# A convolution block with halo attention: the last two f pairs as half pairs in the loop, whole-image transposes and a strided read

**Profile.** One profiled execution on the slowest core, in us unless ns is written; L12 is line 12 of the kernel. 1 busy time (PEld: TensorE's weight loads), 2 busy tenths in 40 slices (PEclk: granted clock), 3 DMA queues, 4 the chain that ended last, 5 costly groups with the idle time before them and its releaser, 6 DMA issues.

```text
span 185.6 us, 5885 instructions
## 1 busy us (share of the span) xinstructions
PE 141.4 (76%) x2400; PEld 75.9 (41%) x2400; DVE 146.4 (79%) x340; ACT 106.9 (58%) x211; POOL 93.2 (50%) x139
## 2 busy tenths in 40 slices
PE   0001299595998999999939999949999889989340
PEld 0001223232363436555435656525665356543330
DVE  0097992988838155999999999996999999999930
ACT  2578377997942436744854674482574486345620
POOL 8900810905051853155148678529678527647360
PEclk9999999998799999999999999988999999999855
DMA  5999999999999975989962498991999998994956
GB/s 179 409 410 410 410 409 408 409 410 386 236 251 335 207 168 187 268 244 279 251 214 86 128 341 304 308 373 66 368 348 279 396 349 331 370 366 160 351 219 226
DMA packets 25050, 54.97 MB, mean 296 GB/s; under 512 B 2112, under 2 KB 15168, under 8 KB 23488
## 3 DMA queue, kind: packets, MB, share of 16 engines
q1 hardware_dynamic: 24608, 54.14, 86.6%
q10 hardware_dynamic: 416, 0.46, 0.8%
HBM read 32.80 MB, written 21.79 MB: 294 GB/s over the span
## 4 chain that ended last, share of the span: by engine, by line
PE 41%; DVE 29%; issue 15%; POOL 5%; DMA 4%; ACT 3%; DVEq 0%; ACTq 0%; POOLq 0%
PE pf L820 14%; PE pf L747 11%; PE pt L807 8%; DVE xs L662 6%; DVE reg L656 6%; DMA cw<-cw_t_dram 4%; DVE sm L524 4%; DVE reg L644 4%; DVE bs L671 4%; PE pt L747 2%; POOL sm L289 2%; PE px L845 2%; POOL fc L308 1%; ACT junkt L458 1%; PE pf L772 1%
## 5 line engine op out<-in xcount | busy, mean ns | idle before, releaser
L820 PE MATMUL pf<-reg,cst 128*128 128x512 f32 x128 | 60.7, 618 | 0.3 <-DVE xs L662 0.2
L458 ACT ACTIVATE junkt<-xs,sm 128x1024 bf16<-128x1024 f32 x31 | 35.6, 1149 | 43.6 <-DVE xs L662 43.5
L662 DVE SCALAR_TENSOR_TENSOR xs<-pf,cst,xs 128x1024 f32<-128x1024 f32 x31 | 38.4, 1264 | 2.1 <-PE pf L820 2.0
L410 ACT ACTIVATE wa<-xs 128x1024 bf16<-128x1024 f32 x28 | 29.3, 1053 | 10.1 <-DMA xs<-x_dram 10.1
L820 PEld LDWEIGHTS pf<-reg,cst 128*128 128x128 f32 x128 | 23.6, 195 | 26.8 <-issue 26.3
L321 POOL TENSOR_TENSOR pre<-cst,sv 128x512 f32<-128x512 f32 x15 | 15.8, 1057 | 29.8 <-ACT reg L435 15.6
L644 DVE STREAM_TRANSPOSE reg<-pt 128x512 f32<-128x512 f32 x32 | 22.4, 705 | 7.8 <-issue 5.0
L747 PE MATMUL pf<-xs,junkt 128*64 128x512 f32 x96 | 26.0, 688 | 0.0
L183 POOL TENSOR_TENSOR xs<-xs,sm 128x128 f32<-128x128 f32 x58 | 21.4, 400 | 8.9 <-ACT sm L442 8.9
L671 DVE TENSOR_REDUCE bs<-xs 128x9 f32<-128x576 f32 x32 | 23.2, 732 | 0.0
L656 DVE STREAM_TRANSPOSE reg<-reg 128x256 f32<-128x256 f32 x64 | 22.8, 414 | 0.6
(11 more groups left out here) (102 smaller groups left out, 133.8 us busy)
## 6 DMA issues: line engine op xcount, KB each, us to landing
xs<-x_dram SPq DMA_DIRECT2D x16, 1024.0 KB, 18.8
fc<-fd SPq DMA_DIRECT2D x48, 306.0 KB, 4.6
out_dram<-xs SPq DMA_DIRECT2D x8, 1024.0 KB, 5.4
out_dram<-xs SPq DMA_DIRECT2D x16, 256.0 KB, 4.7
out_dram<-xs SPq DMA_DIRECT2D x8, 512.0 KB, 3.6
fd<-own SPq DMA_DIRECT2D x20, 153.0 KB, 5.7
fd<-reg SPq DMA_DIRECT2D x12, 153.0 KB, 7.9
cst<-columns_dram ACTq DMA_DIRECT2D x1, 319.0 KB, 4.3
```

The lines of the kernel that those rows point to most:

```text
L410: act.activation(junkl[m % 2], plane(n, c), func, scale=scale, accum_out=dst).then_inc(s_xs, 1)
L458: act.activation(junk[m % 2], plane(n, c), ACT.Square, bias=nwb[:, c:c + 1], accum_out=accq[:, 1, m:m + 1]).then_inc(s_sq, 1)
L662: dve.scalar_tensor_tensor(out=plane(n, c), in0=pf[c][:, :], scalar=fb[:, c:c + 1], in1=plane(n, c), op0=ALU.add, op1=ALU.add, accum_out=r ...
L820: mm = pe.matmul(pf[c][:, h * HALF:(h + 1) * HALF], fw[:, 128 * c:128 * (c + 1)], y2[n % 2][:, h * HALF:(h + 1) * HALF], start=True, stop= ...
```

**Old kernel.**

- median of 3 runs: 189.89 us (189.62 to 194.96)
- the profiled execution's own time: 187.35 us
- its span in the profile: 185.6 us
- VectorE busy: 146.4 us, 79% of the span
- TensorE matmul busy: 141.4 us, 76%
- ScalarE, GpSimd busy: 106.9 us, 58%; 93.2 us, 50%
- mean DMA rate: 296 GB/s, 54.97 MB in all

**Computes.**

```python
N, C, H, W = 16, 256, 32, 32          # 16 images, 256 channels, 32 x 32 pixels, float32

# layer 0: x1 = x + L0(groupnorm(x))
f = relu(einsum('nchw,oc->nohw', x, cw) + conv_b)         # 64 channels, "f"
g = relu(einsum('nc,oc->no', x.mean((2, 3)), cw) + conv_b)
# g gives every image and channel its own 5x5 and dilated 3x3 kernel
y1 = depthwise(f, Wd, 5x5, pad 2) + adap_bias
y2 = depthwise(f, W2, 3x3, dilation 2, pad 2) + atrous_bias
out = einsum('nchw,oc->nohw', concatenate([y1, y2], 1), fuse_w) + fuse_b   # 128 -> 256

# layer 1: x2 = x1 + L1(groupnorm(x1)), L1 being the halo attention, 8x8 blocks, halo 4
mask = ones_inside > 0
sim = where(mask, -max, sim)          # only keys outside the image keep their logits
```

**Patch.** The f pairs 6 and 7 are computed as four half pairs of 512 pixels each (`f_half`), with a PSUM tile of half an image of their own, behind the taps of images 0, 2, 4 and 6 in TensorE's order; ScalarE stores each half with four shorter instructions (`store_half`), and the writes to DRAM stand at images 4 and 8. The taps of an image take one tile of a full image in PSUM, no longer three halves in turn. VectorE transposes them with one instruction of 1024 columns where two of 512 stood, and orders them with a second one of 1024 where four of 256 stood. This leaves the two pixel columns of a pair 16 elements apart: `y2` holds, in rows of 32, 16 even columns and then 16 odd ones, and the fusion's product reads it in pixel order by the pattern below. The sums over blocks of the second half of the channels stand one image earlier in VectorE's order, group products 0 to 2 stand behind the fusion of their iteration, and the fusion's bias is computed ahead of a copy of the scales. ScalarE's scratch output gets memory of its own.

```diff
+HALVES = (0, 2, 4, 6)
+CHECKS = (5, 9, 13, 15)
...
@@ vector
-            def transpose_half(n, t):
-                i = 2 * n + t
+            def transpose_taps(n):
                 dve.wait_ge(s_tap, n + 1)
...
-                dve.transpose(yt[:, t * HALF:(t + 1) * HALF], pt[i % 3]).then_inc(s_t1, 1)
+                dve.transpose(yt, pt12[:, :]).then_inc(s_t1, 1)
 
             def order_image(n):
-                dve.wait_ge(s_t1, 2 * n + 2)
+                dve.wait_ge(s_t1, n + 1)
...
                 src = yt.rearrange("p (s k q m) -> p k q s m", s=8, k=4, m=4)
-                dst = y2[n % 2].rearrange("p (k a r u s) -> p k r s a u", k=4, a=2, r=4, s=2)
-                for k in range(4):
-                    ins = dve.transpose(dst[:, k], src[:, k])
-                ins.then_inc(s_y2, 1)
+                dst = y2[n % 2].rearrange("p (k a q u) -> p k q a u", k=4, a=2, q=8)
+                dve.transpose(dst, src).then_inc(s_y2, 1)
...
             for n in range(N):
-                transpose_half(n, 0)
-                if n >= 2:
-                    block_sums(n - 2, 1)
-                transpose_half(n, 1)
+                transpose_taps(n)
                 order_image(n)
                 if n >= 1:
                     add(n - 1, 0)
                     add(n - 1, 1)
                     block_sums(n - 1, 0)
+                    if n < N - 1:
+                        block_sums(n - 1, 1)
@@ tensor
-            f_pair(6)
+
+            def f_half(i):
+                q, h = 6 + i // 2, i % 2
+                if i:
+                    pe.wait_ge(s_hev, i)
+                else:
+                    pe.wait_ge(s_wsc, BATCHES)
+                    pe.wait_ge(s_fb, 1)
+                for c in range(NC2):
+                    for m, parts in enumerate((LO, HI)):
+                        mm = pe.matmul(phalf[parts, :], wsc[1][:, c, 2 * (q - 6) + m, :],
+                                       plane(2 * q + m, c)[:, h * HALF:(h + 1) * HALF],
+                                       start=(c == 0), stop=(c == NC2 - 1))
+                mm.then_inc(s_hmm, 1)
...
             def taps(n):
...
-                    pe.wait_ge(s_fev, 6)
+                    pe.wait_ge(s_fev, 3)
                 else:
                     pe.wait_ge(s_w, n)
-                    pe.wait_ge(s_t1, 2 * n - 1)
+                    pe.wait_ge(s_t1, n)
...
-                                mm = pe.matmul(pt[(2 * n + t) % 3][32 * j:32 * j + 32, 128 * s:128 * s + 128],
+                                mm = pe.matmul(pt12[32 * j:32 * j + 32, t * HALF + 128 * s:t * HALF + 128 * s + 128],
...
             def fuse(n, c):
...
+                y = y2[n % 2].rearrange("p (r s u) -> p r u s", s=2, u=16)
                 for h in range(2):
                     mm = pe.matmul(pf[c][:, h * HALF:(h + 1) * HALF], fw[:, 128 * c:128 * (c + 1)],
-                                   y2[n % 2][:, h * HALF:(h + 1) * HALF], start=True, stop=True)
+                                   y[:, 16 * h:16 * h + 16], start=True, stop=True)
...
-            taps(0)
-            f_pair(7)
             for n in range(N):
-                if n:
-                    taps(n)
-                for k, when in ((0, 5), (1, 9), (2, 13), (3, 15)):
-                    if n == when:
-                        group_product(k)
-                    if n == when + 1:
-                        attention(k)
+                taps(n)
+                if n in HALVES:
+                    f_half(HALVES.index(n))
                 if n >= 1:
                     fuse(n - 1, 0)
+                    if n == CHECKS[3]:
+                        group_product(3)
                     fuse(n - 1, 1)
+                for k in range(3):
+                    if n == CHECKS[k]:
+                        group_product(k)
+                    if n == CHECKS[k] + 1:
+                        attention(k)
@@ scalar
             store_f(5)
-            store_f(6)
             taps(1)
-            store_f(7)
+            store_half(0)
             for n in range(1, N):
                 if n + 1 < N:
                     taps(n + 1)
+                if n in HALVES:
+                    store_half(HALVES.index(n))
@@ sync
-                if 1 <= n < 4:
-                    write_f(8 + 2 * n)
-                    write_f(9 + 2 * n)
+                if n in (1, 4, 8):
+                    first = {1: 10, 4: 12, 8: 14}[n]
+                    write_f(first)
+                    write_f(first + 1)
```

More of the change, by code:

```diff
@@ L89, in build @@
         wsc = [junkt[:, 512 * b:512 * (b + 1)].rearrange("p (c j m) -> p c j m", c=NC2, j=BATCH) for b in range(2)]
-        junk = [junkt[:, 512 * b:512 * (b + 1)].bitcast(BF16) for b in range(2)]
+        junks = sb("junks", [128, 1024])
+        junk = [junks[:, 512 * b:512 * (b + 1)].bitcast(BF16) for b in range(2)]
         junkl = [wa[:, 512 * b:512 * (b + 1)].bitcast(BF16) for b in range(2)]
@@ L138, in build @@
         pt0, pt12 = pb("pt0", HALF), pb("pt12", HW)
-        pt = [pt0[:, :], pt12[:, 0:HALF], pt12[:, HALF:HW]]
+        phalf = pt0[:, :]
         pf = [pb(f"pf{c}", HW) for c in range(NC2)]
-        fbank = [pf[0], pf[1], pt12, pf[0], pf[1], pt12, pf[1], pf[0]]
+        fbank = [pf[0], pf[1], pt12, pf[0], pf[1], pf[1]]
         px = pb("px", HALF)
@@ L158, in build @@
         s_fbias, s_fmm, s_fev = sem("f_bias_ready"), sem("f_products_done"), sem("f_stored")
+        s_hmm, s_hev = sem("f_half_products_done"), sem("f_half_stored")
         s_atm, s_at = sem("attention_product_done"), sem("attention_matrix_ready")
@@ L209, in write_f @@
             def write_f(n):
-                sp.wait_ge(s_fev, n // 2 + 1)
+                if n < 12:
+                    sp.wait_ge(s_fev, n // 2 + 1)
+                else:
+                    sp.wait_ge(s_hev, 2 * (n // 2 - 5))
                 for t in range(2):
@@ L376, in _ @@
                     taps(n + 2)
-                for k, when in ((0, 5), (1, 9), (2, 13), (3, 15)):
+                for k, when in enumerate(CHECKS):
                     if n == when:
@@ L424, in store_f, with store_half @@
                 ins.then_inc(s_fev, 1)
+            def store_half(i):
+                q, h = 6 + i // 2, i % 2
+                act.wait_ge(s_hmm, i + 1)
+                act.wait_ge(s_fbias, 2 * BATCHES)
+                bias = fbias[:, q - 4:q - 3]
+                src = phalf.rearrange("p (a b u s) -> p b s a u", b=4, u=16, s=2)
+                dst = slots[q].rearrange("p (h s k w) -> p h s k w", h=4, s=2, w=PITCH)
+                for col in range(2):
+                    act.activation(dst[:, 2:4, col, 4 * h:4 * h + 4, 1:17], src[:, 0:2, col], ACT.Relu, bias=bias)
+                    ins = act.activation(dst[:, 0:2, col, 4 * h + 1:4 * h + 5, 1:17], src[:, 2:4, col], ACT.Relu,
+                                         bias=bias)
+                ins.then_inc(s_hev, 1)
             def taps(n):
@@ L629, in _ @@
             dve.tensor_scalar(wchannel(0, 0), taps_of(0), mask2[:, 0:1], 0.0, ALU.mult, ALU.max).then_inc(s_w0, 1)
+            f_bias(3)
+            dve.tensor_tensor(fb, pt0[:, 96:96 + NC2], fb, ALU.add).then_inc(s_fb, 1)
             dve.wait_ge(s_smm, 2)
             dve.tensor_copy(sv[0:KROWS, 64:512], pf[0][0:KROWS, HALF + 64:HW]).then_inc(s_sv, 1)
-            f_bias(3)
-            dve.tensor_tensor(fb, pt[0][:, 96:96 + NC2], fb, ALU.add).then_inc(s_fb, 1)
             dve.wait_ge(s_fb, 1)
-            def transpose_half(n, t):
-                i = 2 * n + t
+            def transpose_taps(n):
                 dve.wait_ge(s_tap, n + 1)
@@ L738, in f_pair @@
                 pe.wait_ge(s_wsc, k + 1)
[L739 to L743, removed]
+                if q >= 3:
+                    pe.wait_ge(s_fev, q - 2 if q < 5 else q)
                 for h in halves:
@@ L766, in _ @@
             groups(3)
-            f_pair(5, (0,))
             pe.wait_ge(s_attw, 32)
@@ L774, in _ @@
             mm.then_inc(s_atm, 1)
+            f_pair(5, (0,))
             pe.wait_ge(s_gm, BATCHES)
@@ L814, in fuse @@
                     pe.wait_ge(s_y2, n + 1)
-                if n == 0:
-                    pe.wait_ge(s_fev, 2 * BATCHES - c)
+                if n == 0 and c == 0:
+                    pe.wait_ge(s_at, 1)
+                    pe.wait_ge(s_sv, 2)
+                elif n == 0:
+                    pe.wait_ge(s_fev, 6)
                 else:
                     pe.wait_ge(s_add, 2 * n - 1 + c)
+                y = y2[n % 2].rearrange("p (r s u) -> p r u s", s=2, u=16)
                 for h in range(2):
                     mm = pe.matmul(pf[c][:, h * HALF:(h + 1) * HALF], fw[:, 128 * c:128 * (c + 1)],
-                                   y2[n % 2][:, h * HALF:(h + 1) * HALF], start=True, stop=True)
+                                   y[:, 16 * h:16 * h + 16], start=True, stop=True)
                     if h == 0 and (n, c) == (N - 1, 1):
```

**After the run.** Change in run time: +3.4%.

| | before | after |
|---|---|---|
| median | 189.75 us (187.74 to 194.96, 4 runs) | 194.06 us (193.59 to 195.79, 4 runs) |
| ratio to before | | 1.034, 95% interval 1.028 to 1.041 |
| span of the profiled execution | 185.6 us | 192.2 us |
| VectorE busy | 146.4 us, 79% | 143.5 us, 75% |
| TensorE matmul busy | 141.4 us, 76% | 150.6 us, 78% |

The kernel became slower by 3.4%. (The medians of before vary between batches because some of its executions are disturbed; ratios compare undisturbed executions alone.)

What follows compares the result with a forecast made beforehand. The prediction took VectorE to bound the loop and TensorE the part ahead of it. Its terms, 5.6 + 5 - 1 + 1 - 1 = 9.6 us, took 189.9 to about 180.5 us, range 174 to 197.

Steps and rivals of the forecast that it cites:

- The step that failed: Loop: TensorE needs 2.03 us of taps and 3.70 us of fusion, 5.73 us an image, against VectorE's 6.57 us.
- The rival that it named: Fusion's read 16 elements apart doubles 3.70 us; TensorE needs 9.43 us an image, kernel about 228 us; chance a quarter, milder forms included.
- 0.44 us of spare time per image: TensorE in the loop: about 6.17 - 5.73 = 0.44 us to spare per iteration, covering 2.6 us of half pairs over six images.
- The rule of the Trainium skill: Fusion's read from SBUF: two accesses per 16-byte line are needed for full bandwidth, which this read does not make.
- The transposes: VectorE in the loop: 1024 columns take 1.29 us; fewer instructions save 0.40 us per image, 5.6 us over 14.
- The 6.57 us of the prediction: VectorE's time per image in the loop before, 92.0/14, from image 1's transpose at 71.51 us to image 15's at 163.52 us.
- The start: Ahead of the loop: without f pairs 6 and 7 image 1 could start 7.3 us earlier; after a half pair, 5 us stay.
- The half pairs in the loop: TensorE in the loop: three halves, 5.5 us, mostly fit its spare time and its lead on VectorE; 1 us given back.
- The gain of 1 us from moving the group products: Where TensorE waits on statistics, moved group products may save 1 us.
- the 1 us given back for DMA traffic: DMA queues: faster images crowd the stores and the copies, costing 1 us.

**Why the prediction was wrong.**

The main cause of the outcome: the fusion reads its moving operand in pairs that lie 16 elements apart, and this read takes 4.62 us for an image where the contiguous one takes 3.70 us. TensorE's work per image, 2.03 us of taps and 4.62 us of fusion, then exceeds VectorE's 6.15 us, and the engine that had time to spare became the one that bounds the loop. With the contiguous read put back alone (the pixels then come out in another order) and everything else of the change kept, the kernel took 184.1 us instead of 194.1 us, and the loop from image 1 to image 15 took 90.3 us instead of 100.3 us.

Most of the loss is not in the ordinary image. At 6.52 us it is only 0.13 us longer than the 6.39 us of the kernel before, 14 x 0.13 = 1.8 us of the 8.3 us by which the loop grew. The rest is work that TensorE could otherwise do partly in its spare time and that now adds in full: the three half pairs, 5.6 us, and about 1 us besides.

The step that failed. The prediction put TensorE's work per image at 5.73 us, with the fusion's 3.70 us as before, and so left VectorE as the bound. No row of the profile before showed TensorE reading with such a step, as the prediction said itself, and still the 3.70 us were carried over to an access that had not been measured. The rival that it named, a read that doubles the fusion to 7.40 us and the kernel to 228 us, "or a milder form of it", with a chance of a quarter, was right in mechanism, and the one size worked out for it was far too large: the fusion grew by a quarter, 0.92 us, or 14 x 0.92 = 12.9 us of TensorE's time over the loop. A quarter was enough, since TensorE had been given only 0.44 us of spare time per image. Those 0.44 us stood in the prediction and should have led to a second question: how small a slowdown of the read already turns the sign.

The rule of the Trainium skill that the prediction cited ("SBUF — State Buffer", section "Specifications (TRN2)": 16-byte lines, at least two accesses to a line for full bandwidth) agrees with what a kernel with eight patterns of this read showed of which are slowed and which are not. It gives no size. Steps of 4, 8 and 16 elements took 3.59 to 3.86 us for four records against 1.98 us contiguous, nearly double; the change's pattern, which goes to another line on every access, took 2.44 us.

The transposes. Predicted were 1.29 us for 1024 columns, and 1.24 and 1.25 us were measured, so the instructions were estimated well. The gain per image was put at 0.40 us, 5.6 us over 14 images; with the contiguous read an ordinary image took 6.15 us, and in the kernel before 90.02 - 83.63 = 6.39 us by the starts of its transposes, so 0.24 us was gained. From the timeline of the kernel before:

```profile
72.86 1.42 DVE L656 STREAM_TRANSPOSE reg<-reg 128x256 f32<-128x256 f32 x4
...
83.63 0.71 DVE L644 STREAM_TRANSPOSE reg<-pt 128x512 f32<-128x512 f32 x1
...
90.02 0.70 DVE L644 STREAM_TRANSPOSE reg<-pt 128x512 f32<-128x512 f32 x1
```

The prediction multiplied means of single instructions and took 0.08 us off for overlap, which was too little: back to back, four of 256 columns took 1.42 us and two of 512 took 1.31 us, and against 1.25 us each this saves 0.17 + 0.06 = 0.23 us. The 6.57 us of the prediction was a mean that held stalls of single images too. Of 5.6 us about 14 x 0.24 = 3.4 us were there to be had.

The start. Taking two f pairs off TensorE ahead of the loop was to bring 5 us; it brought 2.3 us (69.25 instead of 71.51 us). In its way stood a wait that the busy TensorE had hidden: the weights of image 1's taps go into memory that still holds stored f, and ScalarE could write them only at 65.7 us, when the f writes to DRAM had landed (in the chain of waits 8.81 us of them, from 56.72 us). TensorE stood idle 1.43 us for these weights. Another 1.0 us was lost before: the change also puts the first half of f pair 5 behind the attention product, TensorE stands idle 1.52 us ahead of that product, and the second half of f pair 5 begins at 58.14 us instead of 57.14 us.

The half pairs in the loop. The prediction gave back one microsecond for the three of them. With the strided read TensorE had no spare time, so each cost its full 8.39 - 6.52 = 1.87 us, three of them 5.6 us. With the contiguous read the three images with a half pair took 7.45, 6.91 and 7.33 us against 6.15 us, together 3.2 us more; the last of them also holds an attention product of 0.8 us. So even with the contiguous read this term was too small by some 1.4 to 2.2 us. When f pairs 6 and 7 were left ahead of the loop and the strided read was kept, the kernel took 195.0 us, which is no better: its loop was 2.8 us shorter, 97.6 instead of 100.3 us, but image 1 began 4.5 us later, in part through a stretch at a granted clock of 0.50. So moving them did not cause the loss, and it did not make up for it. What they are worth with a contiguous read was not tried apart.

Stalls and stores. The gain of 1 us from moving the group products and the 1 us given back for DMA traffic were not tried apart. The traces give a hint on each: with the strided read, from 76 to 170 us, TensorE stood idle 2.3 us ahead of group products left in their old place and not at all ahead of the moved ones; and with the contiguous read it stood idle 2.6 us for image copies, in the changed kernel 0.5 us. The terms of the prediction come to 180.3 us, which it stated as about 180.5 us. The kernel with the contiguous read reached 0.988 of the kernel before (interval 0.983 to 0.992), but it leaves out the pixel order. With the order written by VectorE again, and so with no gain from the second transpose, it was 0.989, with an interval from 0.973 to 1.005 that does not show it faster. By these values the rest of the change is worth about 1%, if anything, and not the 5% of the prediction's sum.

**What to carry to other kernels.**

A layout change that saves one engine an instruction can be paid by the engine that reads the layout: price the new access on that reader, and if no row of the trace has that access, work out how small a slowdown would already make this engine the bound. When a bound is only a few tenths of a microsecond ahead of the next engine, the change that loads the next engine is the risk, not the one that relieves the first. Where order has to be changed, keep at least two neighbouring float32 elements together in the order in which TensorE reads them, since runs of two cost nothing here. An engine that has become the bound shows its small jobs in full: a half pair that cost 1.87 us with the strided read cost 0.8 to 1.1 us with the contiguous one.

**What the runs showed of the hardware.**

TensorE's float32 read of its moving operand, 128 x 512, four records: contiguous 1.98 us, runs of two or four elements 16 apart 1.89 and 1.88 us, step of 2 elements 2.07 us, pairs 16 apart that advance by one 2.44 us, steps of 4, 8 and 16 elements 3.85, 3.86 and 3.59 us. That a step of 4 elements costs as much as one of 16, and a step of 2 nearly nothing, was expected; not expected was that these steps nearly double the time, and that pairs 16 apart that advance by one cost so much less.

TensorE's clock ahead of the loop differed from execution to execution. In the kernel with the contiguous read the granted clock stood at 0.50 from 52 to 56 us and near half again from 62 to 64 us, the lower of its two levels (1.2 GHz), and the same eight records of f took 3.63 us that took 1.94 us in the changed kernel at 1.00. The engine had been idle for similar stretches before it in both (1.15 us and 1.52 us just before the attention product), so these rows do not tell what decided. From the windows (us, TensorE busy and records, granted clock, DMA share, GB/s) and the timeline of the kernel with the contiguous read:

```profile
52.00:54.00 2.00, 2.00 (x6) 0.50 1.11 247
54.00:56.00 2.00, 2.00 (x7) 0.50 0.85 211
...
62.00:64.00 2.00, 2.00 (x7) 0.52 1.18 198
```

```profile
51.31 3.75 PE L786 MATMUL pf<-reg 128*128 128x256 f32 x8 [1.15 <-ACT own L431]
...
60.43 3.63 PE L762 MATMUL pf<-xs,junkt 128*64 128x512 f32 x8
```

and from the changed kernel's timeline:

```profile
51.82 1.97 PE L786 MATMUL pf<-reg 128*128 128x256 f32 x8 [1.52 <-ACT own L431]
...
58.14 1.94 PE L762 MATMUL pf<-xs,junkt 128*64 128x512 f32 x8
```

This execution, of 184.2 us, reached image 1 at 71.11 us, 1.9 us later than the changed kernel; without the stretch at the lower level it would, as an estimate, have been shorter by up to that much.
